# A two-layer image network on one core: interpolations moved around the last probabilities, the gate's product moved, first statistics moved ahead of the weights

## Chip, cores and metric

The kernel runs on one core of a Trainium2 chip. The metric is the device time of one execution in microseconds (us). The core has a matrix engine (TensorE, PE in the rows), a vector engine (VectorE, DVE), a scalar engine (ScalarE, ACT), a general engine (GpSimd, POOL) and a queue engine that issues most transfers (SyncE, SP). They run their own instruction streams in order and meet only at semaphores.

## What is computed

Eight images of 112 x 112 positions with 48 channels go through two layers, in 32-bit floats:

```python
x = x + _L0_conv_ref(_ln_c(x), ...)   # window attention, 3 heads, then a gate per channel
t = t + _L0_ffn_ref(_ln_t(t), ...)    # two linear layers in 8-bit floats
x = x + _L1_conv_ref(_ln_c(x), ...)   # upsample x2, linear, polynomial, linear, filter, downsample
t = t + _L1_ffn_ref(_ln_t(t), ...)    # two linear layers in 8-bit floats
```

The window attention works on windows of 7 x 7 positions. Its output is multiplied, channel by channel, with a gate: a sigmoid of two small networks that see the mean and the maximum of the output over the whole image.

```python
avg = out.mean(axis=(1, 2)); mx = out.max(axis=(1, 2))
a = relu(avg @ mlp1_w1 + mlp1_b1) @ mlp1_w2 + mlp1_b2
m = relu(mx @ mlp2_w1 + mlp2_b1) @ mlp2_w2 + mlp2_b2
return out * sigmoid(a + m)[:, None, None, :]
```

So no element of the output of an image's attention can be finished before its last strip is through.

## The kernel before

The semaphores and the order of the work are written by hand, with one function per stage and engine. The images overlap: a turn of the main loop (`Fori(1, B - 2) as i`) runs the attention of image i+1, then `fine`, which does the second convolution of image i, the first pair of linear layers of image i+1 and the second pair of image i-1, then `down` and `turn` (the second halves of the interpolations, and the first halves for the next image). Images count from 0; in this document image n is named by its own attention stage, behind which the convolution of image n-1 follows.

The attention runs over 16 strips of 7 columns. A strip goes to PE for transposes, queries, keys, values and scores; DVE adds the bias and subtracts the maximum (`biased`, `less_max`), ACT takes exponentials, DVE divides (`norm`), PE transposes the probabilities (`probs`, L1521), ACT evacuates them, PE multiplies with the values (`outputs`, L1534) and projects (`project`, L1543), and DVE adds and pools (`project_out`, `pooled`). PE works one strip ahead, so that behind the last strip there is nothing of the attention left to fill its waits.

`fine` works in steps of 4 rows of the upsampled image, 56 a image. For a step POOL copies the rows into the buffer `ysl` (L751; there is one such buffer), `step_a` on PE interpolates them (L1592) into a bank, DVE copies that into `us` (`step_u`, L941) and then half of it into `he` (`step_uc`, L949), ACT copies the other half (`linear`), `step_b` multiplies with the first layer's weights (L1604 for one part, L1608 for the other two), ACT squares (`squares`), `step_c` multiplies with the second layer's weights (L1620, L1623), and `step_t` and `step_d` (L1633, L1640) interpolate back. The first `step_d` of an image is in the first step of the loop body, `body(..., 0)`.

The start of a `fine` is spread over the end of the attention and the stage of the gate: `step_a` of step 0 comes between the last `probs` and the last `outputs`; `gates` has `step_b` of step 0, `step_a` of step 1 and `step_b` of step 1 between the gate's small products. On DVE `gate_steps` has the gate's small steps, on ACT the exponential. After that DVE multiplies the first chunk with the gate (`job_gate`, L584, L587), takes the statistics of up to three chunks at once (`sums` at L506, `job_mean` at L515, then centring by DVE and, for the image that is a stage behind, by POOL at L528; squares by ACT at L537; `job_var`, `job_rstd`, `job_q`), and only behind `job_q` comes `step_u` of step 2, for which the first step of the body waits on PE.

At the start SP issues the loads of image 0, then 24 weights, then image 1; POOL and ACT issue 49 small transfers each for the table of positions (`spread_positions`). DVE waits for all weights, casts them (L815 to L836), counts `s_cw` up to 5, and then runs `stats(0)`, the statistics of image 0 in four groups: a sum by DVE (L353), centring by POOL (L366), a square by ACT (L372), a sum by DVE (L361), then a root by ACT and four short steps by DVE. POOL and ACT wait for `s_cw` of 5 before their parts.

## Time and profile before

| | before |
|---|---|
| median of three runs | 4767.07 us (4762.73 to 4770.90) |
| the profiled execution, its own time | 4767.37 us |
| its span, first to last instruction | 4765.5 us |
| mean granted clock of TensorE | 0.924 |
| busy: PE, DVE, ACT, POOL | 4223.4, 3730.8, 3272.7, 819.6 us |

Lines are those of the program. In a timeline row stand start and length of a group of instructions, its engine, its line, what it writes and reads, its count, and in brackets how long the engine had been idle and who released it. Matmuls overlap in PE's pipeline, so lengths of neighbouring groups overlap a little. The granted clock is 1.00 at 2.4 GHz and 0.50 at 1.2 GHz.

### The profile page before, as it was taken

What the parts mean: (1) busy time and instruction counts of PE and PEld (TensorE: products, weight loads), DVE (VectorE), ACT (ScalarE), POOL (GpSimd) and SP (SyncE); (2) the same over time, 40 slices, a digit from 0 to 9 for tenths busy, and PEclk for the clock granted to TensorE, in tenths of its full rate; (3) what the DMA queues carried; (4) which work ended last, traced back from release to release, by engine and by line L of the source; (5) the groups of instructions that cost most, each with busy time, mean ns of one, the idle gap of its engine ahead of it and who ended that gap; (6) DMA issues with size and microseconds to landing.
All of it is one profiled execution on the core that took longest, in us unless ns stands there. A gap on an engine that the chain in (4) does not pass through costs nothing.

```text
span 4765.5 us, 156154 instructions
## 1 busy us (share of the span) xinstructions
PE 4223.4 (89%) x55480; PEld 2756.7 (58%) x55480; DVE 3730.8 (78%) x7139; ACT 3272.7 (69%) x6414; POOL 819.6 (17%) x1024
## 2 busy tenths in 40 slices
PE   3835899988998889988999889998899898999996
PEld 2714755566555755567555665566655575556554
DVE  4877967787888878879788888878788797885556
ACT  2634767666886768857687668766688676886775
POOL 4101200121112201131110311122111220111104
PEclk9956989988999989989899889998899898999996
DMA  2000000000001000010000100000000100000000
GB/s 57 1 0 1 1 1 0 0 22 1 8 7 27 2 3 8 7 25 1 5 7 7 24 1 6 7 23 7 2 8 7 25 1 4 7 7 6 9 7 24
DMA packets 29188, 43.77 MB, mean 9 GB/s; under 512 B 10632, under 2 KB 24776, under 8 KB 28936
## 3 DMA queue, kind: packets, MB, share of 16 engines
q1 hardware_dynamic: 24624, 40.32, 3.3%
q8 instruction: 165, 2.70, 0.2%
q14 instruction: 87, 0.71, 0.0%
q10 hardware_dynamic: 2744, 0.01, 0.0%
q0 software_dynamic: 1568, 0.03, 0.0%
HBM read 21.05 MB, written 19.27 MB: 8 GB/s over the span
## 4 chain that ended last, share of the span: by engine, by line
PE 62%; DVE 22%; issue 7%; ACT 5%; ACTq 1%; DVEq 1%; POOL 1%; DMA 1%; POOLq 0%; SPq 0%
PE ps L1608 9%; PE ps L1592 9%; PE ps L1620 9%; PE ps L1623 7%; PE ps L1604 5%; PE ps L1640 5%; PE ps L1633 4%; DVE scratch L853 4%; DVE mx L851 4%; DVE scratch L844 4%; DVE ls L857 3%; ACT pr L1233 3%; PE ps L664 2%; PE ps L678 2%; PE ps L682 2%
## 5 line engine op out<-in xcount | busy, mean ns | idle before, releaser
L1196 ACT ACTIVATE gs<-ps 128x448 f32<-128x448 f32 x448 | 242.0, 540 | 497.7 <-PE ps L1623 497.2
L1196 ACT ACTIVATE scratch<-ps 128x512 f32<-128x512 f32 (+3 forms) x512 | 398.0, 805 | 205.7 <-PE ps L1521 197.2
L751 POOL COPY ysl<-arena 112x192 f32 (+1 forms) x448 | 178.2, 398 | 2040.0 <-PE ps L1592 2015.5
L941 DVE COPY us<-ps 128x448 f32<-128x448 f32 x448 | 278.6, 622 | 290.3 <-PE ps L1592 277.4
L1289 ACT ACTIVATE he<-ps 64x448 f32<-64x448 f32 x896 | 478.3, 534 | 34.9 <-PE ps L1604 22.3
L1592 PE MATMUL ps<-upT_s,ysl 112*128 112x224 f32 x1792 | 468.9, 386 | 30.9 <-POOL ysl L751 28.5
L1608 PE MATMUL ps<-us,c_w 49*128 49x448 f32 x1792 | 474.1, 607 | 0.0
L1292 ACT ACTIVATE hs<-ps 128x448 f32<-128x448 f32 x896 | 438.4, 541 | 18.0 <-PE ps L1608 7.2
L1620 PE MATMUL ps<-hs,c_w2q 128*64 128x448 f32 x1792 | 443.8, 574 | 2.4 <-ACT he L1289 1.9
L1623 PE MATMUL ps<-he,c_w2q 128*64 128x224 f32 x3584 | 418.1, 354 | 0.0
L1623 PEld LDWEIGHTS ps<-he,c_w2q 128*64 128x64 f32 x3584 | 260.0, 138 | 255.3 <-issue 213.8
L1592 PEld LDWEIGHTS ps<-upT_s,ysl 112*128 112x128 f32 x1792 | 317.5, 198 | 145.6 <-issue 110.3
L1196 ACT ACTIVATE he<-us 49x224 f32<-49x224 f32 x896 | 346.9, 387 | 18.9 <-DVE us L941 2.6
L635 ACT ACTIVATE scratch<-ps 128x448 f16<-128x448 f32 x630 | 332.4, 545 | 34.6 <-PE ps L664 24.9
L949 DVE COPY he<-us 49x224 f32<-49x224 f32 x896 | 241.7, 270 | 86.3 <-PE ps L1623 70.8
L1604 PE MATMUL ps<-us,c_w 49*64 49x224 f32 x3584 | 280.0, 382 | 18.2 <-DVE us L941 7.8
L1633 PE MATMUL ps<-ident_s,gs 128*112 128x128 f32 x1792 | 271.7, 273 | 6.6 <-ACT scratch L635 6.6
L1640 PE MATMUL ps<-gT,dnT_s 112*112 112x192 f32 x896 | 260.0, 372 | 5.2 <-DVE gT L955 5.2
L955 DVE COPY gT<-ps 112x384 f32<-112x384 f32 x448 | 244.8, 546 | 17.4 <-PE ps L1633 16.8
L1521 PE MATMUL ps<-ident_s,pr 128*128 128x128 f32 x1536 | 214.8, 294 | 34.7 <-DVE pr L861 30.6
L1233 ACT ACTIVATE pr<-scratch 128x1176 f32<-128x1176 f32 x128 | 154.5, 1207 | 125.1 <-DVE scratch L853 124.9
L1633 PEld LDWEIGHTS ps<-ident_s,gs 128*112 128x112 f32 x1792 | 218.3, 134 | 35.2 <-ACT scratch L635 9.7
(176 smaller groups left out, 9098.1 us busy)
## 6 DMA issues: line engine op xcount, KB each, us to landing
out<-ostage SPq DMA_DIRECT2D x91, 144.0 KB
xi<-in_x SPq DMA_DIRECT2D x24, 504.0 KB
xi<-in_x SPq DMA_DIRECT2D x8, 450.0 KB
out<-ostage SPq DMA_DIRECT2D x91, 19.5 KB
xi<-in_x SPq DMA_DIRECT2D x24, 68.2 KB
out<-xb SPq DMA_DIRECT2D x3, 504.0 KB
out<-ostage SPq DMA_DIRECT2D x91, 4.5 KB
arena<-in_pos ACTq DMA_DIRECT2D x49, 0.2 KB
```

Of the source, the lines that this page charges most:

```text
L635: nc.scalar.activation(S["h16"][:, k, :], ps[:, banks[1][k], 0:PAIRS * H], ACT.Copy).then_inc(L["h16"], 1)
L1196: return nc.scalar.activation(dst, src, ACT.Copy)
L1233: nc.scalar.activation(pr[:, :, 0:TOK], sx[:, :, :, :].rearrange("p h j k -> p (h j) k"), ACT.Exp).then_inc(at["exp"], 1)
L1289: nc.scalar.activation(he[r, par, x, :, :], ps[r, 3:5, 0:W2], ACT.Square).then_inc(ma["hs"], 1)
L1292: nc.scalar.activation(hs[:, par, k, :], ps[:, 1 + k, 0:PW], ACT.Square).then_inc(ma["hs"], 1)
L1592: i = mm(ps[:, 0, x * W2:(x + 1) * W2], ysl[:, 2 * x:2 * x + 2, :].rearrange("p a b -> p (a b)"), upT[:, :], start=True, stop=True)
L1604: i = mm(ps[to, 3 + s, 0:W2], c_w1[rows, 1, to], us[rows, x * W2:(x + 1) * W2], start=True, stop=True)
L1608: mm(ps[:, 1 + s, 0:PW], c_w1[rows, 2 * s, :], us[rows, :], start=True, stop=True)\
L1620: mm(ps[PAD * s:PAD * s + PAD, 4, 0:PW], c_w2q[:, 0, :], hs[:, par, s, :], start=True, stop=False)
L1623: i = mm(ps[PAD * s:PAD * s + PAD, 4, x * W2:(x + 1) * W2], c_w2q[:, 2 - x, :], he[:, par, x, s, :], start=False, stop=(x == 1))
L1633: i = nc.tensor.transpose(ps[0:W, 5, o:o + 128], gs[:, x * W2 + half * W:x * W2 + (half + 1) * W], ident[:, :])
L1640: mm(ps[0:W, 6, 0:RW], dnT[:, :], gT[:, RW:2 * RW], start=True, stop=True).then_inc(ma["d"], 1)
```

## The change

Four groups of edits, with no operation added or taken away but one.

1. On PE `step_a` of step 0 stands ahead of the last `probs`, and `step_a` of step 1 between the last `probs` and the last `outputs`, no longer behind the transposition of the maxima in `gates`. On DVE `step_u` of step 0 stands ahead of a `pooled`, and `step_u` of step 1 ahead of the two hidden layers of the gate. On POOL the third `ysl` copy stands ahead of the centring.
2. `step_b` is split: `step_b_apart` (L1604) and `step_b_whole` (L1608). For step 1 the gate's product `gp` (L1586) stands between them.
3. The sum of the chunk of the image that is a stage behind (k = 0 in `sums`) moves from `fine` into `gate_steps`, ahead of the wait for `gp`, and with it the wait for `ta["x"]`.
4. `stats(0)` on DVE stands ahead of the wait for the weights and their casts; on POOL and ACT the wait for `s_cw` of 5 stands behind `stats(0)`. ACT's priming activation for the root at that place is removed.

```diff
 # gpsimd
             spread_positions(g, 0)
-            g.wait_ge(s_cw, 5)
...
-                    for t in range(2):
+                    for t in range(3 if j is not None else 2):
                         fine_slice(i * UT_, t)
                 if b is not None:
                     job_center_g(g, p * ROUNDS, p * FT, 0)
...
-                for t in range(2, 4):
+                for t in range(3 if j is not None else 2, 4):
                     fine_slice(i * UT_, t)
...
             stats(0)
+            g.wait_ge(s_cw, 5)
             attention(0)
 # vector: the weights' block, from v.wait_ge(s_ld, NLD) to v.wait_ge(s_cw, 5), moves behind this
             stats(0)
...
                 nc.vector.tensor_reduce(gcol[:, 1:2], ps[0:C, 7, 0:H], AX.X, ALU.max).then_inc(ga["max"], 1)
+                if conv is not None:
+                    step_u(conv * UT_ + 1)
                 v.wait_ge(ga["h1"], i + 2)
...
                     .then_inc(ga["h2r"], 1)
-                if conv is not None:
-                    step_u(conv * UT_ + 1)
                 v.wait_ge(ga["z"], i + 2)
...
                 nc.vector.tensor_copy(gbc[:, :], gcol[:, 7:8].to_broadcast([C, H])).then_inc(ga["gbc"], 1)
+                if b is not None:
+                    v.wait_ge(ta["x"], b * NG + NG + 1)
+                    job_sum(v, 0, i * ROUNDS, xr[:, cols(0, FC), :], first=True, last=False)
                 v.wait_ge(ga["gp"], i + 2)
...
+                if conv is not None:
+                    step_u(conv * UT_)
                 pooled(n0 + NW - 3, NW - 3)
                 if conv is not None:
-                    step_u(conv * UT_)
                     step_uc(conv * UT_, 0, first=True)
...
-                if b is not None:
+                if b is not None and j is None:
                     v.wait_ge(ta["x"], b * NG + NG + 1)
                 if j is not None:
                     job_gate(v, j, p * FT, 0)
-                sums(ks, rn, j, (0, 0, 0), (2, 0, 1))
+                sums(ks, rn, j, (0, 0, 0), (2, 0, 1) if j is None or b is None else (1,))
 # scalar
             a.wait_ge(s_cm, 9)
+            stats(0)
             a.wait_ge(s_cw, 5)
-            prime(ACT.Sqrt)
-            stats(0)
             attention(0, turned=False)
 # tensor
                 nc.tensor.transpose(ps[0:C, 7, 0:H], cmax[:, :], ident[0:H, 0:H]).then_inc(ga["maxt"], 1)
-                if conv is not None:
-                    step_a(conv * UT_ + 1)
                 p.wait_ge(ga["avg"], i + 2)
...
                 if conv is not None:
-                    step_b(conv * UT_ + 1, early=True)
+                    step_b_apart(conv * UT_ + 1, early=True)
                 p.wait_ge(ga["gbc"], i + 2)
                 mm(ps[0:H, 7, 0:C], gbc[:, :], ident[0:C, 0:C], start=True, stop=True).then_inc(ga["gp"], 1)
+                if conv is not None:
+                    step_b_whole()
...
-                probs(n0 + NW - 1)
                 if conv is not None:
                     p.wait_ge(at["vs"], n0 + NW + 1)
                     step_a(conv * UT_)
+                probs(n0 + NW - 1)
+                if conv is not None:
+                    step_a(conv * UT_ + 1)
                 outputs(n0 + NW - 1, 1)
```

## Rows read from the trace of the kernel before

**Rows 1.** Table of stretches: length, busy time per engine, granted clock, transfers' share, GB/s.

```profile
608.50:1150.10 541.60, 499.69 (x6655) 323.47 (x6655) 409.19 (x779) 373.61 (x730) 78.99 (x104) 0.95 0.02 5
1711.10:2277.10 566.00, 525.13 (x6935) 343.33 (x6935) 463.57 (x877) 406.65 (x800) 95.56 (x118) 0.93 0.04 9
2839.70:3400.50 560.80, 520.05 (x6935) 340.77 (x6935) 462.82 (x876) 406.36 (x800) 96.01 (x118) 0.94 0.04 9
```

**Rows 2.** Timeline of PE around the end of image 4's attention.

```profile
2264.64 2.82 PE L1521 MATMUL ps<-ident_s,pr 128*128 128x128 f32 x12 [3.42 <-DVE pr L861]
...
2290.10 1.86 PE L1592 MATMUL ps<-upT_s,ysl 112*128 112x224 f32 x4 [4.79 <-POOL ysl L751]
...
2295.45 0.61 PE L1604 MATMUL ps<-us,c_w 49*64 49x224 f32 x8 [1.10 <-DVE us L941]
...
2300.18 0.58 PE L1640 MATMUL ps<-gT,dnT_s 112*112 112x192 f32 x2
```

**Rows 3.** Timeline of DVE at the same place.

```profile
2277.07 0.18 DVE L881 TENSOR_REDUCE csum<-osum 96x1 f32<-96x32 f32 x1
...
2280.91 0.21 DVE L891 TENSOR_SCALAR gcol<-ps,gb 48x1 f32<-48x1 f32 x1 [1.50 <-PE ps L1574]
...
2285.35 0.21 DVE L910 COPY gate<-ps 112x48 f32<-112x48 f32 x1 [2.10 <-PE ps L1586]
...
2286.95 0.54 DVE L506 TENSOR_REDUCE st<-xr 112x8 f32<-112x384 f32 x1
...
2294.42 0.61 DVE L941 COPY us<-ps 128x448 f32<-128x448 f32 x1
```

**Rows 4.** Table of stretches between changes of the granted clock (the 0.50 or 1.00).

```profile
2262.70:2269.50 6.80, 4.86 (x63) 4.25 (x67) 2.98 (x6) 1.51 (x2) 0.35 (x1) 0.50 0.00 0
...
2272.90:2293.40 20.50, 14.92 (x63) 8.90 (x65) 9.38 (x29) 8.40 (x17) 1.75 (x3) 0.50 0.00 0
...
1706.30:1737.00 30.70, 23.82 (x99) 13.37 (x101) 14.63 (x38) 12.79 (x29) 2.10 (x4) 0.50 0.00 1
...
624.30:631.10 6.80, 6.80 (x26) 3.67 (x24) 2.35 (x5) 2.76 (x6) 0.35 (x1) 0.50 0.00 1
...
2129.60:2133.00 3.40, 3.40 (x51) 3.23 (x45) 2.65 (x2) 0.74 (x1) 0.00 (x0) 0.50 0.03 5
2133.00:2136.40 3.40, 3.20 (x111) 2.02 (x109) 1.72 (x3) 3.30 (x6) 1.92 (x2) 1.00 0.02 5
```

**Rows 5.** Timeline of PE behind image 3's attention.

```profile
1737.94 0.58 PE L1640 MATMUL ps<-gT,dnT_s 112*112 112x192 f32 x2
```

**Rows 6.** Timeline of all engines at the start of the program.

```profile
0.92 41.75 ACTq L701 DMA_DIRECT2D arena<-in_pos  x49
...
43.15 0.56 DVE L815 CAST f_w<-arena 96x768 fp8e5<-96x768 f32 x1 [43.15 <-DMA arena<-in_b_B]
...
51.71 0.97 DVE L836 TENSOR_TENSOR bias_s<-bias_s,arena 128x784 f32<-128x784 f32 x1 [3.95 <-DMA arena<-in_pos]
...
55.24 2.44 POOL L366 TENSOR_TENSOR scratch<-xi,ln_m 112x1344 f32<-112x1344 f32 x1 [20.96 <-DVE ln_m L355]
...
57.71 1.32 ACT L372 ACTIVATE scratch<-scratch 112x1344 f32<-112x1344 f32 x1 [3.45 <-POOL scratch L366]
...
70.17 1.55 DVE L361 TENSOR_REDUCE ln_s<-scratch 112x28 f32<-112x1344 f32 x1 [1.52 <-ACT scratch L372]
...
75.27 1.47 PE L1473 MATMUL ps<-ident_s,xs 112*48 112x112 f32 x7 [28.00 <-POOL xs L745]
```

**Rows 7.** Timeline of PE behind image 1's attention.

```profile
616.46 1.86 PE L1592 MATMUL ps<-upT_s,ysl 112*128 112x224 f32 x4
...
623.84 0.66 PE L1604 MATMUL ps<-us,c_w 49*64 49x224 f32 x8 [2.59 <-DVE us L941]
...
631.80 0.58 PE L1640 MATMUL ps<-gT,dnT_s 112*112 112x192 f32 x2
```

**Rows 8.** Timeline of PE in the attention of image 4, early.

```profile
2130.18 2.82 PE L1521 MATMUL ps<-ident_s,pr 128*128 128x128 f32 x12
```

More of the change, by code:

```diff
@@ L876, in pooled, with gate_steps @@
                     .then_inc(ga["part"], 1)
-            def gate_steps(i, conv):
+            def gate_steps(i, conv, b):
                 v.wait_ge(ga["part"], i * NW + NW + 1)
@@ L962, in step_z, with attention @@
                                                ps[0:W, 6, 0:RW], ALU.mult, ALU.add).then_inc(ma["z"], 1)
-            def attention(i, conv=None):
+            def attention(i, conv=None, b=None):
                 n0 = i * NW
@@ L988, in attention @@
                     pooled(n0 + t, t)
-                gate_steps(i, conv)
+                gate_steps(i, conv, b)
             def evac(i, k):
@@ L1167, in _ @@
             stats(0)
+            v.wait_ge(s_ld, NLD)
+            nc.vector.tensor_copy(f_w1[:, :, :, :].rearrange("p l a n -> p l (a n)"), f_in[:, :, :], saturate=False)
+            nc.vector.tensor_copy(f_w2[:, :, :, :], f_in2[:, :, :, :], saturate=False)
+            nc.vector.tensor_copy(f_b18[:, :, 0:2], f_b1i[:, :, :], saturate=False)
+            nc.vector.tensor_copy(identb[:, :], ident[:, :])
+            nc.vector.tensor_copy(f_b28[:, :, :], f_b2i[:, :, :], saturate=False).then_inc(s_cw, 1)
+            for k in range(3):
+                nc.vector.tensor_scalar(c_w2q[:, k, :], c_w2[:, k, :], c_cf[:, min(k, 1), 2:3], None, ALU.mult)
+                i = nc.vector.tensor_scalar(c_w2l[:, k, :], c_w2[:, k, :], c_cf[:, min(k, 1), 1:2], None, ALU.mult)
+                if k == 2:
+                    i.then_inc(s_cw, 1)
+            v.wait_ge(s_cw, 2)
+            nc.vector.tensor_copy(f_b1[:, :, :], f_b18[:, :, 0:2])
+            nc.vector.tensor_copy(f_b2[:, :, :], f_b28[:, :, :]).then_inc(s_cw, 1)
+            v.wait_ge(s_cl, 1)
+            nc.vector.tensor_copy(c_w2q[0:C1, 1, :], ps[0:C1, 0, 0:PAD])
+            nc.vector.tensor_copy(c_w2q[PAD:PAD + C1, 2, :], ps[PAD:PAD + C1, 0, 0:PAD]).then_inc(s_cw, 1)
+            for s in range(2):
+                v.wait_ge(s_pos[s], 16 * TOK)
+            flat = bias[:, :, :].rearrange("p a (b k) -> p (a b) k", k=TOK)
+            nc.vector.tensor_tensor(flat, flat, posb[:, :].unsqueeze(1).to_broadcast([128, 2 * NP, TOK]),
+                                    ALU.add).then_inc(s_cw, 1)
+            v.wait_ge(s_cw, 5)
             attention(0)
@@ L1178, in _ @@
             with v.Fori(1, B - 2) as i:
-                attention(i + 1, i)
+                attention(i + 1, i, i - 1)
                 fine(i, i + 1, i - 1)
@@ L1182, in _ @@
                 turn(i + 1, i + 2)
-            attention(B - 1, B - 2)
+            attention(B - 1, B - 2, B - 3)
             fine(B - 2, B - 1, B - 3)
@@ L1596, in step_b, with step_b_apart @@
             def step_b(n, early=False):
+                step_b_apart(n, early)
+                step_b_whole()
+            def step_b_apart(n, early=False):
                 p.wait_ge(ma["us"], n + 2)
@@ L1605, in step_b, with step_b_whole @@
                 i.then_inc(ma["b"], 1)
+            def step_b_whole():
                 for s in range(2):
```

23 lines of the change are left out of this document (removed).

## Prediction

> **What bounds the kernel now.** First the table of stretches, cut at the end of each image's attention stage. In the stretch from 2839.70 to 3400.50 the matrix engine PE is busy for 520.05 of 560.80 us [rows 1]: PE sets the pace, and an edit pays only where PE idles or where its clock is low. The next look is at what is left. The stretch from 1711.10 takes 566.00 us with the same 6935 matmuls [rows 1], so images differ by 5.2 us with the same work.
>
> Next the PE timeline around the end of one attention stage, image 4, whose sums for the gate begin at 2277.07 [rows 3]; offsets (+) are from that moment. Before the last transposes of probabilities PE idles 3.42 us for VectorE (DVE). Later it idles 4.79 us until GpSimd (POOL) has copied rows 8 to 11 of the convolution into `ysl`, and 1.10 us until DVE has evacuated `us` of interpolation 2. The first loop step of `fine` starts at 2295.45 (+18.4), and its first product of L1640 at 2300.18 (+23.1) [rows 2]. The DVE timeline of the same place shows the chain that these waits hang on: 1.50 us of idle ahead of L891, behind an interpolation on PE; 2.10 us ahead of the copy of the gate, behind `step_b`'s products of L1608; then gate, statistics, and `us` at 2294.42 [rows 3]. POOL's copy of `ysl` stands behind its centring, which waits for the mean at the end of that chain.
>
> Then the granted clock. It is at half (1.2 GHz) from 2262.70, in that idle time, to 2269.50, and from 2272.90 to 2293.40, 20.50 us. In image 3 that last stretch is 30.70 us long [rows 4], and the first L1640 comes at 1737.94, +26.8 [rows 5]. This is where its slower period comes from. So the changed place is governed by DVE's chain and by PE's clock.
>
> **The change, part by part.**
>
> *Start.* Before, DVE waits for the last weights (casts from 43.15), and the position tables hold `bias` until 51.71; ACT and POOL wait for that too, so the statistics begin after 52.7 and the first transposes run at 75.27 [rows 6]. After, the statistics go ahead of all this. DVE's sums are early, as image 0 is loaded first. What is late next is ACT, whose queue issues position DMAs until 42.67 (0.92+41.75). Its first square starts there plus a table load, some 44.0 (that load is an estimate of 1.3 from 42.67 to 44.0; the priming activation that fetched it is removed). From there the longest path is square 1.32, reduction 1.55, sum 1.55, reduction 1.55, centre 2.44, square 1.32, reduction 1.55, with 0.7 of scaling and signalling: 12.0, so 56.0. The path before, 57.71 to 71.72 (70.17+1.55), took 14.0 for the same [rows 6]; that is its upper bound. From there to the first transposes, over one Newton round of DVE and POOL's two passes, it was 3.6 (71.72 to 75.27). Into this now come three further Newton rounds, 2.7 (an estimate of 0.9 each from those 3.6), and the weights on DVE: 43.15 to 47.76 before (51.71 less 3.95 of idle), 0.97 for `bias`, 0.1: 5.7. So 56.0+3.6+2.7+5.7 = 68.0 against 75.27, a gain of **7.3**. Nothing covers these 5.7 us any more; before, they lay under the load of the positions. Bounds 4 (the 14.0, and a second table load of 1.3) to 10 (no extra load and Newton rounds that hide).
>
> *Interpolation 0 before the last probabilities (L1592).* It fills 0.9 us (full clock) to 1.86 (half) of the 3.42 us idle [rows 2], and nothing is delayed: the waits in front of it (the values evacuated, `ysl` 0 copied) are long satisfied, and it is over some 2 us before the probabilities come. Its evacuation on DVE goes ahead of one pooling step, where DVE has nothing else to do until PE's outputs come. Interpolation 1 takes its old place, so the work between probabilities and gate sums keeps its length; the direct gain there is 0. What can change is the clock: the fall at 2262.70 [rows 4] comes in a stretch that now holds a dense product. Lower bound 0: the clock falls as before. Upper bound 2.3 an image: probabilities 2.82 and interpolation 1.86 [rows 2] at twice the rate. Some 2 us of idle remain between, and the nearest row on that is image 1, where PE idles 2.59 us and the clock is at half from the next stretch on [rows 4, 7]. I take 0.8, near the lower end: 7 x 0.8 = **5.6**.
>
> *Gate.* Interpolation 1 no longer stands in front of the hidden layers, so the 1.50 us of idle ahead of L891 go and `us` 1 comes in, 0.61 like `us` 2 [rows 3]: 0.9 earlier. The gate's product no longer stands behind the products of L1608, so the idle of 2.10 ahead of the copy [rows 3] shrinks to about 0.6: 1.5 earlier. The sum of 0.54 [rows 3] moves into that idle time; its successor then has to wait for its input's semaphore, so 0.3 is saved. Together `us` 2 and the body begin **2.7 earlier**, at +15.7. The wait on the residual that moves along with the sum was satisfied a whole stage before.
>
> *Third `ysl` copy ahead of the centring (POOL).* The 4.79 us of PE idle [rows 2] go: interpolation 2 and `step_c` follow the gate at once and end near +12.3. But the body still needs `us` 2 at +15.7, so this alone moves the idle time from before interpolation 2 to behind it; 3 us of idle stand directly ahead of the body.
>
> *What that idle does to the clock* is seen in image 1, which has no earlier image to centre, so that POOL is free. There interpolation 2 follows the gate at once (616.46), PE then idles 2.59 us, and the body starts at 623.84, +15.3 after 608.50 [rows 1, 7]. That is 3 us ahead of image 4, yet its first L1640 comes at 631.80, +23.3, no earlier than image 4's +23.1 [rows 2, 7]: 8.0 us for the step against 4.7. The clock is at half for 624.30 to 631.10 [rows 4]. If images 2 to 7 become like this, they reach L1640 at 15.7+8.0 = +23.7. Before, four of the six have 22.5 to 23.1 and two 26.8 to 26.9 (the rows of images 4 and 3 stand for them [rows 2, 5]), on average 24.3: gain 0.6, x6 = **3.6**. Bounds: 2.7 an image and 3.8 more in the two late ones if the clock isn't lost, 24; a loss of 3 an image if it stays low for a step more (rival D).
>
> The Trainium skill, "TensorE: Matmul & The Clock Gate", section "HAM oscillation — how this bites in real kernels", describes the same: idle between bursts throttles the clock, and each next burst starts cold. The trace agrees, with 8.0 against 4.7 us.
>
> *Image 1* has DVE's chain shorter still: with the gate 2.4 earlier `us` 2 is there as `step_c` ends, without idle. Gain 2.4 to 5.7 (2.4 plus the 3.3 of 8.0 against 4.7); I take **4**.
>
> *Sum:* 7.3+5.6+3.6+4 = 20.5. The profiled run took 4767.37 us (span 4765.5 and 1.9 around it), 0.3 above the median of the three timed runs; less 20.5 it is 4746.9, so **4747**.
>
> **Rivals.** A, the forecast: the gate's 2.7 us are mostly lost to the clock; 4747, own range 4736 to 4757.
>
> B: the clock is up when the body starts. For it: interpolation 2 and `step_c` now directly follow `step_b`, denser work than before. Against: 3 us without work behind them. Gain 24 in place of 3.6: 4727.
>
> C: the start gains nothing, that is, the statistics don't get ahead, because POOL's and ACT's position DMAs hold them, or because the weights behind them cost what was won. For it: 42.67 is only 10 us before the old start, and 5.7 come uncovered. 4754.
>
> D, slower: PE's earlier end leaves 3 us idle, and the half clock lasts through the body's second step as well. Another step like image 1's costs 3.3 more (8.0 against 4.7). Less 0.6 that is 2.7 for each of six images, 16; with the start's 7.3 and image 1's 4 but nothing at the probabilities the sum is +5: 4772. It decides from a net loss of 1.9 us per image on (11.3 over six). Against: image 3, with 30.70 us at half, has its clock back at 1737.00, within the first step [rows 4, 5].
>
> E: the clock falls at the probabilities whatever stands ahead of them, and transposes don't bring it back; then the 5.6 are gone: 4752. Against: at 2133.00 the clock rose after a stretch with 2.82 us of transposes out of 3.40 [rows 4, 8]. The Trainium skill, same page, "Part 4: PE-mode transpose", says that transposes don't count as activity for the clock gate; these rows speak against that.
>
> **How the numbers follow.** A 0.58, B 0.15, C 0.12, E 0.08, D 0.07. The range: low end 4726, which takes in B; high end 4761, A and C with the start's lower bound and no gain from the clock. About 0.2% (9.5 us) is what a measurement of this kernel can tell from no change. Faster by more needs a time below 4757.5: nearly all of A, B, half of C and most of E, 0.79; within 0.2%: 0.15; slower: 0.06, most of D.
>
> **What would show it.** First transposes near 68. PE's idle of 3.42 us split by an interpolation. The copy of the gate at about +5.9 in place of +8.3, `us` 2 at +14.7. No wait of PE on POOL's `ysl` before interpolation 2, and in its place some 3 us on `us`. First L1640 at +23.7 in all of images 2 to 7, with the half clock reaching 5 to 8 us into the body. A first L1640 near +20.5 would make B right; one beyond +24.5 D. If the body starts later than +17, the gate's chain was read wrongly.

## The result, and the profile after

| | median us | lowest to highest | ratio to before [95% interval] |
|---|---|---|---|
| kernel before | 4762.73 | 4756.71 to 4770.90 | |
| changed kernel | 4741.85 | 4739.24 to 4743.94 | 0.9948 [0.9937, 0.9959] |

The change makes the kernel faster by half a per cent, about 21 us of the medians. The profiled run of the changed kernel took 4739.24 us (span 4737.2), against 4767.37 (span 4765.5) for that of before: 28.1 us between the two profiles, 28.3 between their spans. The working below is about this difference. A single profile is one draw: the runs of the kernel before lie up to 14 us apart.

Timeline of all engines at the start of the changed kernel (start and duration in us, engine, line, operation, tiles, count, and in brackets the idle time before and what ended it):

```profile
41.60 1.28 ACT L372 ACT_TABLE_LOAD   x1 [41.60 <-issue]
42.90 2.54 ACT L372 ACTIVATE scratch<-scratch 112x1344 f32<-112x1344 f32 x2
...
54.13 1.28 ACT L347 ACT_TABLE_LOAD   x1
54.26 1.55 DVE L361 TENSOR_REDUCE ln_s<-scratch 112x28 f32<-112x1344 f32 x1 [1.52 <-ACT scratch L372]
...
59.54 0.55 DVE L1147 CAST f_w<-arena 96x768 fp8e5<-96x768 f32 x1
...
64.17 0.98 DVE L1168 TENSOR_TENSOR bias_s<-bias_s,arena 128x784 f32<-128x784 f32 x1
...
67.62 1.47 PE L1475 MATMUL ps<-ident_s,xs 112*48 112x112 f32 x7 [3.97 <-POOL xs L744]
```

The first transposes come at 67.62 in place of 75.27 [rows 6]. (In the other profiles below they come at 66.5 to 68.5 with the early statistics, and at 74.1 in the one kernel without them, so a microsecond either way is chance.) The statistics start as soon as ACT has issued its transfers, and the weights, cast from 59.54 on, now stand between the statistics and the first transposes. There are two table loads, one for the square and one for the root. The second runs from 54.13 to 55.41 beside DVE's sum that ends at 55.81 (54.26 + 1.55), so it costs nothing.

PE's timeline around the end of image 4's attention; its gate sums begin at 2260.12:

```profile
2245.65 0.99 PE L1594 MATMUL ps<-upT_s,ysl 112*128 112x224 f32 x4
2249.23 1.57 PE L1523 MATMUL ps<-ident_s,pr 128*128 128x128 f32 x12 [2.59 <-DVE pr L834]
2250.59 1.70 PE L1594 MATMUL ps<-upT_s,ysl 112*128 112x224 f32 x4
...
2267.53 1.86 PE L1594 MATMUL ps<-upT_s,ysl 112*128 112x224 f32 x4
...
2275.66 1.02 PE L1610 MATMUL ps<-us,c_w 49*64 49x224 f32 x8 [3.77 <-DVE us L917]
...
2283.05 0.58 PE L1648 MATMUL ps<-gT,dnT_s 112*112 112x192 f32 x2
```

The idle time before the last probabilities is 2.59 us in place of 3.42. PE no longer waits for POOL's `ysl` ahead of interpolation 2; 3.77 us of idle for DVE's `us` take its place directly ahead of the body (L1610) [rows 2]; in images 2, 3, 5 and 6 it is 3.09. The body begins at +15.5 in place of +18.4, but its first product behind step 0 (L1648, before L1640) comes at +22.9 in place of +23.1.

DVE's timeline at the same place:

```profile
2260.12 0.18 DVE L854 TENSOR_REDUCE csum<-osum 96x1 f32<-96x32 f32 x1
...
2262.50 0.62 DVE L917 COPY us<-ps 128x448 f32<-128x448 f32 x1
2263.04 0.20 DVE L866 TENSOR_SCALAR gcol<-ps,gb 48x1 f32<-48x1 f32 x1
...
2265.44 0.55 DVE L506 TENSOR_REDUCE st<-xr 112x8 f32<-112x384 f32 x1
2266.01 0.21 DVE L886 COPY gate<-ps 112x48 f32<-112x48 f32 x1
...
2274.80 0.61 DVE L917 COPY us<-ps 128x448 f32<-128x448 f32 x1
```

Both idle times of [rows 3] are gone. The first hidden layer's step (L866, before L891) stands at +2.92 in place of +3.84, the copy of the gate at +5.89 in place of +8.28, and `us` of interpolation 2 at +14.68 in place of +17.35. The moved sum (L506) lies where the 2.10 us of idle were.

The table of stretches between changes of the granted clock, same image (length; busy time of PE, PEld, DVE, ACT and POOL with counts; granted clock; transfers' share; GB/s):

```profile
2243.80:2250.60 6.80, 4.21 (x88) 3.79 (x72) 5.88 (x9) 2.44 (x6) 0.35 (x1) 1.00 0.01 2
...
2257.40:2271.10 13.70, 12.39 (x56) 6.35 (x57) 7.57 (x22) 7.42 (x15) 1.40 (x2) 0.50 0.00 0
2271.10:2274.50 3.40, 0.79 (x8) 0.28 (x5) 2.48 (x7) 0.65 (x2) 0.00 (x0) 1.00 0.00 0
2274.50:2281.30 6.80, 5.64 (x24) 3.23 (x24) 3.01 (x7) 3.25 (x7) 0.35 (x1) 0.50 0.01 2
2281.30:2284.70 3.40, 3.40 (x30) 1.90 (x31) 2.56 (x7) 1.48 (x4) 0.00 (x0) 1.00 0.00 0
```

The clock has come back to 2.4 GHz at 2271.10, just as PE runs out of work (0.79 us busy in the next 3.40). It falls again for 2274.50 to 2281.30, over most of the body's first step. That step takes 7.4 us (2275.66 to 2283.05), between the 4.7 of image 4 before and the 8.0 of image 1 before [rows 2, 7]. Images 3, 6 and 7 show the same rise and fall; in images 2 and 5 the clock doesn't come back before the body at all, but only at +20.6 and +20.2.

Worked out from rows of this kind for all images, the difference between the two spans divides like this (us, minus is earlier; images 1 to 7 in that order):

```
start to first transposes                  -7.65
last probabilities -> gate sums            -0.92 -0.12 -0.25 -1.53 -0.85 -0.41 -1.89   sum  -5.97
gate sums -> first L1640/L1648             -5.54 -0.48 -3.38 -0.20 -0.55 -3.41 -0.83   sum -14.39
attention, rest of the body, end                                                              -0.3
```

### The profile page after: what moved, and what is told of

The parts are those of the page before. It is cut to its first block, busy times and chain, and to the rows that moved or that the text cites. A ratio compares the mean times of both kernels' runs of the same rounds, so it can differ in the third digit from the quotient of the medians.

```text
span 4737.2 us, 156148 instructions
## 1 busy us (share of the span) xinstructions
PE 4217.3 (89%) x55480; PEld 2746.5 (58%) x55480; DVE 3725.7 (79%) x7139; ACT 3272.5 (69%) x6414; POOL 821.7 (17%) x1024
## 4 chain that ended last, share of the span: by engine, by line
PE 62%; DVE 22%; issue 7%; ACT 5%; ACTq 1%; DVEq 1%; POOL 1%; DMA 0%; POOLq 0%; SPq 0%
PE ps L1616 9%; PE ps L1628 8%; PE ps L1594 8%; PE ps L1631 7%; PE ps L1610 5%; PE ps L1648 5%; PE ps L1641 4%; DVE scratch L826 4%; DVE mx L824 4%; DVE scratch L817 4%; DVE ls L830 3%; ACT pr L1236 3%; PE ps L664 2%; PE ps L678 2%; PE ps L682 2%
## 5 line engine op out<-in xcount | busy, mean ns | idle before, releaser
L1610 PE MATMUL ps<-us,c_w 49*64 49x224 f32 x3584 | 281.0, 383 | 29.4 <-DVE us L917 22.9
L1648 PE MATMUL ps<-gT,dnT_s 112*112 112x192 f32 x896 | 259.6, 372 | 5.2 <-DVE gT L931 5.2
L601 DVE CAST scratch<-scratch 128x896 fp8e5<-128x896 f16 (+1 forms) x420 | 212.8, 507 | 31.9 <-DVE scratch L593 20.3
```

Source lines behind the costliest of these rows:

```text
L1610: i = mm(ps[to, 3 + s, 0:W2], c_w1[rows, 1, to], us[rows, x * W2:(x + 1) * W2], start=True, stop=True)
L1648: mm(ps[0:W, 6, 0:RW], dnT[:, :], gT[:, RW:2 * RW], start=True, stop=True).then_inc(ma["d"], 1)
```

## The experiments

Two theories stood against each other. The first, from the prediction: the place behind the gate is set by PE's clock; the edits bring the work forward, and half of that is lost since the idle time ahead of the body takes the clock away. The rival: the chain of waits sets the time, and the clock's pattern doesn't follow these edits. All kernels were compared with the kernel before on the same chip (medians of 5 to 12 runs); the profile is of one of these runs, and its time stands in a column of its own, as some lie well off the median:

| kernel | median us | profiled run us | ratio to before [95%] |
|---|---|---|---|
| `fill7` | 4732.53 | 4732.53 | 0.9931 [0.9918, 0.9944] |
| `no_third` | 4735.15 | 4734.64 | 0.9941 [0.9927, 0.9956] |
| `no_split` | 4756.58 | 4765.17 | 0.9978 [0.9969, 0.9987] |
| `no_interp` | 4758.62 | 4760.16 | 0.9984 [0.9975, 0.9993] |
| `no_sum` | 4745.39 | 4745.39 | 0.9960 [0.9946, 0.9974] |
| `start_only` | 4758.54 | 4765.42 | 0.9980 [0.9971, 0.9990] |
| `fill_p` | 4732.80 | 4730.98 | 0.9938 [0.9925, 0.9951] |
| `fill_both` | 4725.90 | 4732.73 | 0.9918 [0.9905, 0.9931] |
| `fill_all` | 4737.10 | 4740.39 | 0.9936 [0.9920, 0.9952] |
| `fill_more` | 4723.02 | 4714.44 | 0.9913 [0.9897, 0.9930] |
| `before_fill` | 4766.51 | 4765.98 | 1.0002 [0.9993, 1.0011] |

The kernel before had medians of 4763.57 to 4765.69 beside them. A ratio of 0.001 is 4.8 us. In the diffs `after` is the changed kernel. What the profiles of the kernels show at the two places (first L1640/L1648 after the gate sums; last probabilities to gate sums; us, images 1 to 7):

```
              first L1640/L1648                      probabilities -> gate sums
before        23.3 23.1 26.9 23.1 23.0 27.0 22.5     12.1 12.3 12.0 12.4 12.3 12.2 12.4
after         17.8 22.6 23.5 22.9 22.5 23.5 21.7     11.2 12.2 11.8 10.9 11.5 11.8 10.5
fill7         17.9 20.3 20.6 20.3 20.5 20.4 19.0     12.4 12.4 12.2 12.4 12.4 12.4 10.5
no_third      17.9 24.2 20.7 24.2 20.3 20.8 20.3     11.8 12.4  9.4 12.4 10.9 11.8 10.9
no_split      21.8 24.6 24.9 24.8 24.1 24.1 24.0     10.9 12.3 12.2 12.2 12.7 14.0 12.4
no_interp     18.9 24.6 24.5 22.9 24.2 25.0 22.5     12.1 12.2 12.4 12.1 12.2 12.1 12.3
no_sum        17.9 22.2 23.8 23.8 23.0 24.3 22.5     11.8 12.4 11.8 12.4 12.1 11.4 12.2
fill_p        17.8 23.4 21.6 22.9 22.9 23.4 21.3     10.3  9.5  9.4 10.1 10.1  9.6  9.5
fill_more     17.8 20.3 20.3 20.3 20.3 19.9 19.7     10.0 10.7  9.9  9.6  9.4  9.4  9.6
```

**`fill7`: products that nobody needs, in the idle time ahead of the body.**

```diff
 # tensor, fine, behind step_a(n0 + 2) and step_c(n0, 0)
+                        if b is not None:
+                            for _ in range(7):
+                                mm(ps[:, 6, 0:W2], upT[:, 0:128], upT[:, :], start=True, stop=True)
```

> The changed kernel, and in images 2 to 7 seven products of constant operands (112 rows, 128 columns, 224 moving columns; nobody reads the result) on PE behind step_c of step 0, in the idle of 3 to 4 us ahead of the body. Theory (the idle costs PE's clock): the clock is up when the body starts, the first step_d comes near +20.5 after the gate sums where the changed kernel has 21.7 to 23.5, and the run is 6 x 2.3 = 14 us faster than the changed kernel; 6 us faster if the products overrun the idle by 1 us. Rival (the first step is long because it waits for DVE and ACT, whatever the clock): no gain, or 0 to 9 us slower than the changed kernel by the overrun.

PE's timeline in image 4 of this kernel, whose gate sums begin at 2257.7, and then its table of stretches by clock:

```profile
2270.08 3.29 PE L1748 MATMUL ps<-upT_s 112*128 112x224 f32 x14
2273.30 0.61 PE L1610 MATMUL ps<-us,c_w 49*64 49x224 f32 x8
...
2278.03 0.58 PE L1648 MATMUL ps<-gT,dnT_s 112*112 112x192 f32 x2
```

```profile
2258.00:2270.90 12.90, 11.58 (x47) 5.50 (x44) 7.87 (x24) 7.53 (x16) 1.40 (x2) 0.50 0.00 1
2270.90:2274.30 3.40, 3.40 (x23) 2.62 (x24) 2.90 (x7) 1.10 (x3) 0.00 (x0) 1.00 0.00 0
```

The only addition is 3.29 us of work with no result, where PE idled before (each product counts as two matmuls in the trace, hence x14). The clock is up from 2270.90 on and stays up, the body's first step takes 4.7 us (2273.30 to 2278.03), and images 2 to 6 have their L1648 at +20.3 to +20.6 in place of +22.5 to +23.5. So the idle time ahead of the body is what costs the clock. Of the price that the prediction put on it, 8.0 against 4.7 us, the 4.7 is confirmed; the 8.0 is the most that it costs, as the same step takes 6.9 to 8.0 us in images 2 to 7 of the changed kernel. All of it together is 15.5 us earlier at that place than in the changed kernel, but the ratio is only 0.0017 lower, 8 us, with intervals that just overlap. The rest is given back elsewhere: the stretch from the probabilities to the gate sums, which had gained 6.0 us over seven images, gains 1.0 here, and the attention up to the probabilities is 2.9 us longer, all of it in image 7. Whether the filling itself shifts where the clock falls at the next place is not shown: `no_sum`, which fills nothing, loses most of the gain at the probabilities too.

**`no_third`: the third copy of `ysl` back behind POOL's centring.**

```diff
-                    for t in range(3 if j is not None else 2):
+                    for t in range(2):
...
-                for t in range(3 if j is not None else 2, 4):
+                for t in range(2, 4):
```

> The changed kernel with the third ysl copy of POOL back behind the centring. Theory (idle directly ahead of the body costs the clock): interpolation 2 starts near +10.4 and step_c ends near +15.4, so PE has work until the body starts near +16.4; the first step_d is near +21 where the clock has come back in that work and near +24.4 where it has not; with the former in 4 images of 6, as in the kernel before, 0 to 8 us faster than the changed kernel, and with half of them about the same. Rival (the third copy is what brings the body forward, the clock is as it is): body 0.9 later in each of six images, 5 us slower than the changed kernel.

PE's timeline in image 2 of this kernel (gate sums at 1135.7) and in image 5 (2817.2):

```profile
1146.05 1.86 PE L1594 MATMUL ps<-upT_s,ysl 112*128 112x224 f32 x4 [2.89 <-POOL ysl L750]
...
1151.79 1.02 PE L1610 MATMUL ps<-us,c_w 49*64 49x224 f32 x8 [0.69 <-ACT gs L1199]
...
1159.86 0.58 PE L1648 MATMUL ps<-gT,dnT_s 112*112 112x192 f32 x2
...
2832.78 0.61 PE L1610 MATMUL ps<-us,c_w 49*64 49x224 f32 x8 [0.69 <-ACT gs L1199]
...
2837.52 0.58 PE L1648 MATMUL ps<-gT,dnT_s 112*112 112x192 f32 x2
```

The wait for `ysl` is back, 2.89 us, and the body starts at +16.1 and +15.6, about as before the copy was undone (+15.5). The idle time now lies ahead of interpolation 2, with dense work between it and the body. Where the clock has returned in that work, the step takes 4.7 us (image 5, and 3, 6 and 7 likewise), otherwise 8.1 (images 2 and 4). The intervals of this kernel and of the changed one overlap, so this part of the change brings nothing that could be measured.

**`no_split`: the gate's product back behind the whole of `step_b`.**

```diff
-                    step_b_apart(conv * UT_ + 1, early=True)
+                    step_b(conv * UT_ + 1, early=True)
                 p.wait_ge(ga["gbc"], i + 2)
...
-                if conv is not None:
-                    step_b_whole()
```

> The changed kernel with step_b of step 1 whole again ahead of the gate's product. Theory (the gate stands on the path to the body through DVE's statistics): the copy of the gate 1.5 later (near +7.4), us of step 2 near +16.2, and 1.5 us more in each of seven images, 10 us slower than the changed kernel. Rival (what the gate gains the clock takes back): body 1.5 later but the first step_d no later than +23, 0 to 3 us slower.

DVE and PE timelines of image 4 of this kernel (gate sums at 2269.9):

```profile
2276.62 0.21 DVE L886 COPY gate<-ps 112x48 f32<-112x48 f32 x1 [0.86 <-PE ps L1586]
...
2286.28 1.02 PE L1608 MATMUL ps<-us,c_w 49*64 49x224 f32 x8 [5.21 <-DVE us L917]
...
2294.68 0.58 PE L1646 MATMUL ps<-gT,dnT_s 112*112 112x192 f32 x2
```

The gate is 0.85 us later than in the changed kernel (+6.74 against +5.89); the prediction had put 1.5 on this part. PE's idle time ahead of the body grows to 5.21 us, and images 2 to 7 all have the low clock there, with the first product at +24 to +25 and a first step of 7.7 to 8.5 us. The loss is 0.0030 in the ratio, 14 us: 0.85 us on the chain in each of seven images would be 6. The profiled run lost more than the median, 25.9 us by its span: 13.9 at this place, 6.9 from the probabilities to the gate sums, and most of the rest in the attention.

**`no_interp`: both interpolations and their evacuations at their old places.**

```diff
 # tensor; on vector, step_u(0) and step_u(1) go back in the same way
                 nc.tensor.transpose(ps[0:C, 7, 0:H], cmax[:, :], ident[0:H, 0:H]).then_inc(ga["maxt"], 1)
+                if conv is not None:
+                    step_a(conv * UT_ + 1)
...
+                probs(n0 + NW - 1)
                 if conv is not None:
                     p.wait_ge(at["vs"], n0 + NW + 1)
                     step_a(conv * UT_)
-                probs(n0 + NW - 1)
-                if conv is not None:
-                    step_a(conv * UT_ + 1)
```

> The changed kernel with interpolations 0 and 1 and their evacuations back at their old places (third ysl copy, split step_b, moved sum and early statistics stay). Theory: probabilities to gate sums back at 12.1 to 12.4 us (+0.8 in seven images), the hidden layers again behind interpolation 1, so gate near +6.8 and body near +16.4, together 10 to 14 us slower than the changed kernel. Rival (interpolations were hidden at either place): 0 to 3 us slower.

DVE's timeline in image 4 (gate sums at 2268.7):

```profile
2272.53 0.21 DVE L864 TENSOR_SCALAR gcol<-ps,gb 48x1 f32<-48x1 f32 x1 [1.50 <-PE ps L1575]
...
2275.55 0.21 DVE L886 COPY gate<-ps 112x48 f32<-112x48 f32 x1
```

The idle time of 1.50 us is back as in [rows 3], and the gate comes 1.0 later than in the changed kernel, at +6.9. The ratio rises by 0.0036, 17 us. Neither the split nor the interpolations bring much alone: without the one the kernel is at 0.9978, without the other at 0.9984, and the early start alone is at 0.9980. Why they need each other stays open. In this kernel it is not the length of the first step, which takes 7.5 us on average over images 2 to 7, as in the changed kernel; what this profile loses is 1.0 to 1.8 us at the body's start in each image, and all but 0.2 of the 6.0 us at the probabilities.

**`no_sum`: the moved sum back in `fine`.**

```diff
 # vector, gate_steps
-                if b is not None:
-                    v.wait_ge(ta["x"], b * NG + NG + 1)
-                    job_sum(v, 0, i * ROUNDS, xr[:, cols(0, FC), :], first=True, last=False)
 # fine: the wait and sums(..., (2, 0, 1)) as before
```

> The changed kernel with the sum of the chunk of the earlier image back in fine. Theory: the mean and us of step 2 come 0.3 later in six images; the idle ahead of the body grows by as much, 2 us slower than the changed kernel in all, within the noise. Rival (the wait that moved along with the sum holds the gate): faster than the changed kernel by the time that the copy of the gate comes earlier than +5.88.

DVE's timeline in image 4 of this kernel (gate sums at 2260.12):

```profile
2266.00 0.21 DVE L883 COPY gate<-ps 112x48 f32<-112x48 f32 x1 [0.70 <-PE ps L1583]
...
2275.07 0.62 DVE L914 COPY us<-ps 128x448 f32<-128x448 f32 x1
```

The gate is where it was, with 0.70 us of idle ahead of it (predicted: 0.6), and `us` comes at +14.95 in place of +14.68: the 0.3 that the prediction gave the sum. The time can't be told from that of the changed kernel.

**`start_only`: the kernel before with the early statistics alone.**

```diff
 # the kernel before
             stats(0)
+            g.wait_ge(s_cw, 5)
...
 # vector: the weights' block behind stats(0); scalar: stats(0) ahead of the wait, prime(ACT.Sqrt) removed
```

> The kernel before, with only the statistics of image 0 moved ahead of the wait for the weights on DVE, POOL and ACT. Theory (the parts of the change add up): first transposes at 67.6 where the kernel before has 75.27, and 7.6 us less in the whole run. Rival (PE's clock falls and rises at other places after the shift and gives it back): 0 to 4 us less.

```profile
68.33 1.47 PE L1472 MATMUL ps<-ident_s,xs 112*48 112x112 f32 x7 [3.97 <-POOL xs L744]
```

PE's timeline at the start shows a gain of 6.9 us. The ratio of 0.9980 agrees with it (9.5 us, with an interval from 5 to 14), and speaks against the rival's 0 to 4. The profiled run itself is only 2.2 us shorter than that of before (spans 4763.3 and 4765.5): its attention stages and what follows the last image's first step took longer. So the gain at the start reaches the time on the median of the runs, and a single run can lose it again elsewhere.

**`fill_p`: products without use ahead of the last probabilities.**

```diff
+            def dense(n, bank):
+                for _ in range(n):
+                    mm(ps[:, bank, 0:W2], upT[:, 0:128], upT[:, :], start=True, stop=True)
...
                     step_a(conv * UT_)
+                    dense(4, 1)
                 probs(n0 + NW - 1)
```

> The changed kernel, and in images 1 to 7 four products of constant operands (nobody reads the result) on PE between interpolation 0 and the last probabilities, in what is left of PE's idle there (2.4 us). Theory (PE's clock at that place is decided by what PE does in that idle): the probabilities run at full clock in all seven images, they take 1.6 us and the gate sums follow 9.5 to 10.5 us after them, where the changed kernel has 10.5 to 12.2, on average 11.4; 7 x 1.4 = 10 us faster than the changed kernel. Rival (the clock falls there whatever stands ahead): no gain, and up to 7 us slower where the products delay the probabilities.

PE's timeline of image 4 (gate sums at 2249.5):

```profile
2235.83 0.99 PE L1598 MATMUL ps<-upT_s,ysl 112*128 112x224 f32 x4
2236.65 1.68 PE L1470 MATMUL ps<-upT_s 112*128 112x224 f32 x8
2239.39 1.53 PE L1527 MATMUL ps<-ident_s,pr 128*128 128x128 f32 x12 [1.06 <-DVE pr L834]
```

With 1.06 us of idle left in place of 2.59, the last probabilities run at the full clock (1.53 us) and the gate sums come 9.4 to 10.3 us behind them, in all seven images; before it was 12.0 to 12.4. This speaks against the rival, by which the clock falls there whatever stands ahead. The place behind the gate is left as it was, +21.3 to +23.4 in images 2 to 7. Of the 11.4 us that this place wins over the changed kernel the ratio shows 5, though the intervals overlap.

**`fill_both`: both fillings, four products and seven.**

```diff
+                        if b is not None:
+                            dense(7, 6)
...
+                    dense(4, 1)
```

> The changed kernel with both sets of idle products, four ahead of the last probabilities and seven ahead of the body. In the run with the seven alone the body began at full clock (15 us), but the time from probabilities to gate sums went back to that of the kernel before (5 us) and the attention began slower (3 us). Theory (each stretch's clock is decided by the work right ahead of it, and the places are open to both): both gains at once, 20 to 25 us faster than the changed kernel, near 4719. Rival (the clock gives back at one place what it got at another): as with the seven alone, near 4732.

Both places keep nearly what they had alone: first L1648 at +20.0 to +20.3 in images 2 to 7, and 9.6 to 10.7 us from probabilities to gate sums. In images 2 and 3 the clock had already fallen, 16 us ahead of the gate sums; the four products then ran at half rate and brought it back only during the probabilities, which took 1.83 and 2.01 us. The ratio is 0.9918. Its interval lies below that of the changed kernel. But the profiled run was no shorter than that of `fill7` (span 4730.8 against 4730.6). Most of what is missing in that run against the expected 4719 lies in the last image's attention; PE's timeline there, and the table of stretches by clock:

```profile
3812.68 1.62 PE L1486 MATMUL ps<-xT,wqkv_s 48*96 48x392 f32 x4 [2.85 <-issue]
```

```profile
3799.00:3812.50 13.50, 8.91 (x304) 7.35 (x291) 9.85 (x10) 8.18 (x14) 3.23 (x4) 1.00 0.01 4
3812.50:3826.20 13.70, 13.52 (x201) 11.02 (x203) 6.92 (x8) 5.29 (x10) 0.10 (x1) 0.50 0.00 1
```

PE stood still for 2.85 us with no wait that the profile names, and then the clock was at half for 13.70 us. That attention took 11 us longer than in the kernel before. The only transfer in that idle time is one that fetches instructions, which points to the instruction fetch. That is argued, not shown. The median is 6.8 us below this run, so not every run need have it.

**`fill_all`: products at every wait of the place.**

```diff
 # fill_both, and between the last two outputs
+                if conv is not None:
+                    dense(2, 1)
 # behind maxt, behind h2 and behind step_b_apart, each
+                    dense(1, 5)
 # ahead of the body
-                            dense(7, 6)
+                            dense(12, 6)
```

> The changed kernel with idle products at every wait of PE between the last probabilities and the body: four ahead of the probabilities, two between the last projections, one each behind the maxima's transposition, the second hidden product and the first part of step_b, twelve ahead of the body. Theory: the clock is at full from the probabilities to the body, last projection and step_b of step 0 run at twice the rate, the gate sums come 9 us after the probabilities, and the run is 25 to 40 us faster than the changed kernel. Rival (the products stand in the way of the gate's small ones): gate 0.5 to 1.5 later, so 4 to 10 us slower than with the four and the seven.

DVE's timeline in images 4 (gate sums at 2249.56) and 5 (2807.96):

```profile
2254.38 0.20 DVE L886 COPY gate<-ps 112x48 f32<-112x48 f32 x1
...
2815.11 0.21 DVE L886 COPY gate<-ps 112x48 f32<-112x48 f32 x1 [0.40 <-PE ps L1595]
```

In images 2 and 4 the clock is never at half there: the gate comes at +4.8 and L1648 at +19.2. In the other five it falls all the same. The added products then run at half rate in front of the gate's own, so that the gate comes at +7.15 (+6.4 in image 3) and the filling turns into a delay. The result, 0.9936, is no better than that of `fill7`. The delay is not the only reason in the profiled run; PE's timeline in image 7's attention:

```profile
3790.70 0.28 PE L1540 MATMUL ps<-scratch 49*32 49x49 f32 x5 [2.03 <-issue]
...
3804.20 0.27 PE L1540 MATMUL ps<-scratch 49*32 49x49 f32 x3 [1.92 <-issue]
```

PE stands still here too, twice, and the stage takes 13.0 us longer than in the kernel before. In all five kernels with products added to the change this stage is longer than before, by 2.2 us (`fill7`) to 13.0, and such standstills (of 0.4 us or more) add up to 1.0 to 5.3 us in it; in the other kernels it differs by less than 1 us and has none. What moves the standstills into this image is not shown.

**`fill_more`: `fill_both` and two products ahead of the last-but-one outputs.**

```diff
 # tensor, the last attend: between probabilities and outputs
+                elif conv is not None:
+                    p.wait_ge(at["vs"], n + 2)
+                    dense(2, 1)
```

> The changed kernel with idle products at three places: two ahead of the last but one outputs (PE waits 1.3 us for ACT there), four ahead of the last probabilities, seven ahead of the body. In the run with the last two sets, two images of seven had the clock at half before the idle began, so that the four products took longer and the probabilities began 2 us late. Theory (that fall comes from the thin work of the last strip): the clock falls in no image before the probabilities, which come 9.5 to 10.1 us ahead of the gate sums in all seven, and the run is 3 to 8 us faster than that one, near 4720. Rival (the fall doesn't depend on these 1.3 us, or the two products delay the outputs): 0 to 4 us slower than that one.

PE's timeline of image 4 (gate sums at 2244.5):

```profile
2227.43 0.92 PE L1470 MATMUL ps<-upT_s 112*128 112x224 f32 x4
...
2234.94 1.53 PE L1527 MATMUL ps<-ident_s,pr 128*128 128x128 f32 x12 [1.03 <-DVE pr L834]
...
2256.73 2.92 PE L1470 MATMUL ps<-upT_s 112*128 112x224 f32 x14
2260.08 0.61 PE L1617 MATMUL ps<-us,c_w 49*64 49x224 f32 x8 [0.44 <-DVE us L917]
...
2264.82 0.58 PE L1655 MATMUL ps<-gT,dnT_s 112*112 112x192 f32 x2
```

This is the fastest kernel of the study, median 4723.02, ratio 0.9913 [0.9897, 0.9930]: clearly below the changed kernel, though not to be told from `fill_both`. All six products ahead of the probabilities and the seven ahead of the body compute nothing that is used. As expected, the last probabilities run at the full clock in all seven images (1.53 us), where `fill_both` missed it in two; the gate sums follow in 9.4 to 10.7 us, a little wider than the 9.5 to 10.1 expected.

**`before_fill`: the kernel before, with five products ahead of interpolation 2.**

```diff
 # the kernel before, tensor, fine
+                        if b is not None:
+                            for _ in range(5):
+                                mm(ps[:, 6, 0:W2], upT[:, 0:128], upT[:, :], start=True, stop=True)
                         step_a(n0 + 2)
```

> The kernel before, with five products of constant operands in PE's idle of 4.8 us ahead of interpolation 2, in images 2 to 7 (nobody reads the result); nothing of the change. Theory (the two late images of the kernel before are late by the clock alone): the first step_d comes near +22.8 in all six, where the kernel before has 22.5 to 23.1 in four and 26.9 in two; 6 x 1.5 = 9 us faster than the kernel before. Rival (they are late for another reason): two images stay near +26.9, no gain.

PE's timeline in image 3 (gate sums at 1711.3), a late one in the kernel before [rows 5]:

```profile
1719.44 4.10 PE L1738 MATMUL ps<-upT_s 112*128 112x224 f32 x10
...
1729.49 0.61 PE L1604 MATMUL ps<-us,c_w 49*64 49x224 f32 x8 [0.90 <-DVE us L941]
...
1734.22 0.58 PE L1640 MATMUL ps<-gT,dnT_s 112*112 112x192 f32 x2
```

The two images that were late by 3.8 us are not late any more: L1640 at +22.9 to +23.0 in images 2 to 6. So their lateness was the clock: before, it came back only at +26.0 and +26.1 in them, and with the idle ahead of interpolation 2 filled it is back before the body in all of images 2 to 6. (Which images are late varies: in the profile of `start_only`, without products, they are 4 and 6.) Image 7 isn't helped, with +24.0 in place of +22.5. Yet the time is the same, 1.0002. Of the 8.4 us gained at this place in the profiled run some 4 are given back in the attention stages and 3.8 between the first step and the next attention. Not all of that is the clock: in the attention of images 5 and 6 PE stands still for 1.24 and 0.97 us with no wait that the profile names, which the profile of the kernel before doesn't have.

## Why the prediction came out as it did

**The start** gained 7.65 us, predicted 7.3. The path was the predicted one: ACT's queue, square, and the weights in between (59.54 to 65.15, 5.6 us against 5.7). Two misses within it nearly cancel: the first square began at 42.90, 1.1 us earlier than estimated, and the path from it to the end of the last sum took 12.9 us (42.90 to 55.81) in place of 12.0. The Trainium skill, "ScalarE: Activation LUTs", section "What ACT_TABLE_LOAD costs", gives about 1283 ns for a load; both loads here show 1.28 us. The second is hidden. As the start varies by a microsecond from profile to profile, an agreement within 0.4 us is in part luck.

**The gate** went nearly as predicted in its three terms: 0.92 for the interpolation ahead of the hidden layers (predicted 0.9), 1.4 for the gate's product (1.5), counted from `gbc` to the copy of the gate, and 0.28 for the sum (0.3). `us` 2 stands at +14.7 as forecast. PE's idle time went from POOL's `ysl` to DVE's `us`, 3.77 us where "3 us of idle" were forecast, and 3.09 in four other images. Together that makes `us` of interpolation 2 come 2.67 us earlier, where 2.7 were forecast.

**What the clock takes of that** is the step that missed. The prediction read: "If images 2 to 7 become like this, they reach L1640 at 15.7+8.0 = +23.7", a gain of 3.6 us in all. They reach it at +22.8 on average (21.7 to 23.5), and the gain was 8.85 us (24.27 - 22.79 = 1.48, times six). The term of 8.0 us for the first step, taken from image 1, was too large: the clock comes back inside the step, at +20.1 to +23.0, so it took 6.9 to 8.0 us, 7.5 on average. That is 3.2 of the 5.2 us that were missed. The other 2 are the body's start, at +15.5, and in image 7 at +14.3. Nearly all that these six images gained, 6.8 of 8.85, came from images 3 and 6, whose late first step is gone. The other four gained 0.2 to 0.8 each, though their body starts 2.7 to 3.5 us earlier: so the forecast that the gate's gain is "mostly lost to the clock" held. `fill7` gives the price directly: L1648 comes 2.0 to 3.2 us earlier in each of images 2 to 7 once the clock is up.

**Image 1** gained 5.5 us, predicted 4 within 2.4 to 5.7. Its first step ran at the full clock (4.7 us), the upper of the two cases. The body starts at +13.0, 2.3 us earlier (2.4 forecast), but not "without idle": PE still idles 1.56 us ahead of it, 2.59 before.

**The probabilities** gained 5.97 us in the profiled run, predicted 5.6, but this agreement is in part luck. Behind the interpolation the clock falls now before the last probabilities (image 2, -0.12 us) and now after them (image 4, -1.53; they took 1.57 us in place of 2.82). In `no_sum`, with the same work at this place, the sum over seven images was 1.6 us and in `no_split` nothing was gained. Why the clock holds in one image and not in the next stays open; `fill_p` shows that work in the idle time ahead makes it hold in all seven images, and `fill_both` that the same work doesn't where the clock has fallen earlier (images 2 and 3).

**The rivals.** B (the clock is up when the body starts) did not occur in images 2 to 7, but its price of 24 us at this place was right: `fill7` has 24.5 there, though only part of it reaches the time. C fell with the start's 7.65 us. D (the half clock lasts through the second step) did not occur: the clock is back by +23.0 in all of these images. E (the clock falls at the probabilities whatever stands ahead, and transposes don't bring it back) is refuted in its first half by `fill_p`, where the clock doesn't fall. Against its second half stand the rows from before: the clock rose behind a stretch that was mostly transposes, 2.82 us of 3.40 [rows 4, 8]. The rule of the Trainium skill, "TensorE: Matmul & The Clock Gate", "Part 4: PE-mode transpose", that transposes don't count as activity, doesn't agree with these rows. They are of float32, and the page's own measurement is of bf16; no run here separates the two.

**The sum:** 7.65 + 5.97 + 5.54 + 8.85 = 28.0 of the 28.3 us between the spans, where 20.5 were predicted. By the medians of five runs the change brings 20.9. That this is nearly the 20.5 forecast is in part luck: the terms were checked on one pair of profiles, where they give 7.5 more, and most of that is the term of images 2 to 7. The forecast time of 4747 is 5 above the 4741.85 measured, since it started from the profiled run of before (4767.37), 4.6 above the median of that kernel's five runs. The parts can't be priced one at a time: undone, the split costs 14 us, the interpolations 17 and the sum 6 (within the noise), and the start alone brings 9.5; that adds up to more than the whole, 25 by the ratio, and undoing the third copy gains 3 (within the noise).

## What to carry to other kernels

Where an engine's clock falls in idle time, a wait that is moved is not yet a wait that is won: look at what work stands between the idle time and the next long step, and read the granted clock over that step before and after. An edit that shortens such a place by 2.7 us in each image may bring 0.5, and products with no use in the idle time may bring 2 more; but fill only idle time that is there in any case, since products in front of a chain delay it when the clock falls all the same. Price the parts of a change against the full change and against each other, as their worth need not add up.

## What was not expected of the hardware

- Work without use makes the kernel faster: thirteen products in each of images 2 to 7 bring the ratio from 0.9948 to 0.9913.
- A gain at one place can vanish at others without an edit there: `before_fill` ended the two late images, worth 3.8 us each, and its time stayed the same (1.0002 [0.9993, 1.0011]).
- PE can stand still for 2.85 us with no wait that the profile names, at a place whose code was not touched (`fill_both`, image 7), and the clock was then at half for 13.70 us. Shorter standstills lie in the attention of single images in most of the profiles, the changed kernel's among them (1.25 us in image 4), and none of 0.4 us or more in that of the kernel before, which is one more reason to look at more than one profile. Their cause is not shown.
